# A transformer layer on eight cores: the starts of two weight loads spread out, and the last tile cut in three pieces

**Profile.** The page is one execution under the profiler, slowest core; times in us unless marked ns, Lnnn a source line. Parts: engine busy times, 40 slices in busy tenths (PEclk is TensorE's granted clock), DMA queues, the critical chain, the costliest instruction groups (busy, mean ns, idle before and its releaser), DMA issues.

```text
span 720.2 us, 21977 instructions; the slowest of 8 cores (716.1 to 720.2 us)
## 1 busy us (share of the span) xinstructions
PE 679.9 (94%) x9112; PEld 429.9 (60%) x9112; DVE 264.8 (37%) x612; ACT 600.8 (83%) x603; POOL 125.3 (17%) x163
## 2 busy tenths in 40 slices
PE   2899999999999998999999999999998989999996
PEld 1556765657665765676567656665676555444443
DVE  4843322232233222322332233223321333556563
ACT  3558999999999998999999999999999899354444
POOL 7660000000000010000000000021010121465654
PEclk9999999999999999999999999999999999999999
DMA  8979500111000019110110100040043000335332
GB/s 243 287 107 173 92 2 2 16 16 18 2 16 2 3 18 146 16 17 2 20 27 3 17 1 3 2 169 9 2 60 61 2 2 3 118 120 169 121 117 118
DMA packets 13345, 41.88 MB, mean 58 GB/s; under 512 B 1600, under 2 KB 1728, under 8 KB 13248
## 3 DMA queue, kind: packets, MB, share of 16 engines
q0 software_dynamic: 5904, 15.21, 13.8%
q1 hardware_dynamic: 7056, 25.17, 10.2%
q10 hardware_dynamic: 288, 0.10, 0.1%
HBM read 46.76 MB, written 8.39 MB: 77 GB/s over the span
## 4 chain that ended last, share of the span: by engine, by line
PE 88%; ACT 3%; DVE 3%; issue 3%; DMA 1%; POOL 0%; SPq 0%; DVEq 0%; ACTq 0%; POOLq 0%
PE sc L372 18%; PE pv L400 16%; PE fl L219 14%; PE fl L258 8%; PE sc L523 5%; PE fl L345 4%; PE fl L328 4%; PE sc L466 4%; PE fl L466 3%; PE sc L219 3%; ACT P L384 2%; PE fl L424 2%; DMA aoT<-x 1%; PE pv L523 1%; PE fl L291 1%
## 5 line engine op out<-in xcount | busy, mean ns | idle before, releaser
L384 ACT ACTIVATE P<-sc,cb 128x1024 bf16<-128x1024 f32 x512 | 528.3, 1116 | 30.5 <-PE sc L372 20.5
L400 PEld LDWEIGHTS pv<-v,P 128*128 128x128 bf16 x4096 | 155.0, 97 | 47.3 <-issue 20.0
L400 PE MATMUL pv<-v,P 128*128 128x65 bf16 x4096 | 170.7, 193 | 6.9 <-DVE ao L416 2.6
L372 PE MATMUL sc<-qT,kT 64*128 64x256 bf16 x2048 | 157.7, 272 | 2.5 <-ACT P L384 1.9
L372 PEld LDWEIGHTS sc<-qT,kT 64*128 64x128 bf16 x2048 | 78.5, 94 | 42.2 <-issue 24.3
L534 ACT ACTIVATE S<-S 128x512 f32<-128x512 f32 x32 | 20.1, 629 | 58.1 <-DVE S L530 58.1
L258 PE MATMUL fl<-wv,S 128*128 128x128 bf16 x960 | 63.8, 219 | 1.7 <-DVE g L308 0.4
L258 PEld LDWEIGHTS fl<-wv,S 128*128 128x128 bf16 x960 | 54.1, 98 | 12.1 <-issue 11.6
L219 PE MATMUL fl<-S,wq 128*128 128x512 bf16 x224 | 57.9, 381 | 0.6
L219 PE MATMUL fl<-S,wk 128*128 128x512 bf16 x200 | 51.7, 381 | 1.0 <-DVE aoT L431 0.2
L270 DVE CAST v<-fl 128x512 bf16<-128x512 f32 x29 | 20.1, 691 | 80.1 <-PE fl L258 80.1
(11 more groups left out here) (128 smaller groups left out, 577.1 us busy)
## 6 DMA issues: line engine op xcount, KB each, us to landing
xs<-x SPq DMA_DIRECT2D x22, 512.0 KB, 5.3
out<-S SPq DMA_DIRECT2D x15, 512.0 KB, 2.9
aoT<-x SPq DMA_DIRECT2D x8, 512.0 KB, 10.9
wk<-wqkv POOLq DMA_DIRECT2D x8, 256.0 KB, 9.4
wq<-wqkv POOLq DMA_DIRECT2D x8, 256.0 KB, 4.7
wv<-wqkv POOLq DMA_DIRECT2D x8, 256.0 KB, 5.1
bufA<-w1t POOLq DMA_DIRECT2D x4, 512.0 KB, 12.6
bufB<-w POOLq DMA_DIRECT2D x4, 512.0 KB, 22.8
```

The costliest lines, as they stand in the source:

```text
L372: ins = TE.matmul(sc[s][:, 512 * h + QC * i:512 * h + QC * (i + 1)], kT[p % 2][64 * h:64 * (h + 1), 128 * m:128 * (m + 1)], qT[p % 2][64 * ...
L384: exp_in[t] = s_se.inc(SE.activation(P[t % NPB][:], sc[s][:], AF.Exp, bias=cb[p % 2][:], scale=0.125))
L400: ins = TE.matmul(bank[PV0][:, col:col + 65], P[t % NPB][:, off:off + 128], v[p % 2][:, VW * (2 * m + h):VW * (2 * m + h) + 65], start=(u ...
```

**Timings so far.**

| what | value |
|---|---|
| median of 3 runs | 722.56 us (722.51 to 790.77) |
| the profiled execution's own time | 721.76 us |
| its span, slowest core | 720.2 us (cores 716.1 to 720.2) |
| TensorE matmul busy | 679.9 us (94%) |
| ScalarE busy | 600.8 us (83%) |
| VectorE busy | 264.8 us (37%) |
| GpSimd busy | 125.3 us (17%) |
| chain that ended last | TensorE 88%, ScalarE 3%, VectorE 3%, issue 3%, DMA 1% |

**Computes.**

```python
def attn(x, Wq, Wk, Wv, Wp):          # x: (8, 2048, 1024), 16 heads of 64
    q, k, v = x @ Wq, x @ Wk, x @ Wv  # split into heads
    attn = softmax(einsum('bnhk,bmhk->bhnm', q, k) / sqrt(64))
    out = einsum('bhnm,bmhv->bnhv', attn, v).reshape(B, N, D)
    return x + out @ Wp

def ffn(x, weight, aux1, aux2, bias): # all weights 1024 x 1024
    return tanh(x @ weight @ aux1 @ aux2 + bias)

x = x + attn(layernorm(x), Wq, Wk, Wv, Wp)
x = x + ffn(layernorm(x), weight, aux1, aux2, bias)
```

**Patch.**

`load_big` no longer takes a wait. The quarters of w3 and of wp are put into a queue, and the loop over the steps takes one out at a time: at step 1 of each chunk, and in the last two pairs at steps 1 and 3; GpSimd then waits for the v products of the step before. The last tile no longer goes through `unit_ff`: it is worked in pieces of 512, 256 and 256 columns, and its additions of x1, with their stores, come on VectorE after the bias sums of all three.

```diff
-        def load_big(dst, sems, wn, after):
+        def load_quarter(dst, sems, wn, i, after):
             need(GP, *after)
-            got = []
-            for i in range(4):
-                got.append(sems[i].inc(GP.dma_start(dst[:, 2048 * i:2048 * (i + 1)],
-                                                    big_d[wn][:, 2048 * i:2048 * (i + 1)])))
-            return got
+            return sems[i].inc(GP.dma_start(dst[:, 2048 * i:2048 * (i + 1)], big_d[wn][:, 2048 * i:2048 * (i + 1)]))
+
+        def load_big(dst, sems, wn):
+            return [load_quarter(dst, sems, wn, i, []) for i in range(4)]
+
+        quarters = deque()
...
             if (e, ch) == (NK - 1, 1):
-                fold["w3_in"] = load_big(bufA, d_A, "w3", [fold["w12_mm"]])
+                fold["w3_in"] = []
+                for i in range(4):
+                    quarters.append(lambda t, i=i: fold["w3_in"].append(
+                        load_quarter(bufA, d_A, "w3", i, [fold["w12_mm"], t])))
...
             if (ct, fh) == (NK - 1, 1):
-                fold["wp_in"] = load_big(bufC, d_C, "wp", [fold["w123_mm"]])
+                fold["wp_in"] = []
+                for i in range(4):
+                    quarters.append(lambda t, i=i: fold["wp_in"].append(
+                        load_quarter(bufC, d_C, "wp", i, [fold["w123_mm"], t])))
...
+        def last_tile():
+
+            t = NT - 1
+            sums = []
+
+            def add_and_store(h, c0, w, m):
+                need(VE, m)
+                m = s_ve.inc(VE.tensor_add(h, h, x1_tile(t)[:, c0:c0 + w]))
+                need(SP, m)
+                d_o[t % 3].inc(SP.dma_start(out_d[128 * t:128 * (t + 1), c0:c0 + w], h))
+
+            for c0, w in ((0, 512), (512, 256), (768, 256)):
+                b = next_bank()
+                need(TE, fold["w123_in"], xn2T_in[t])
+                for k in range(NK):
+                    ins = TE.matmul(bank[b][:, 0:w], xn2T[t % 3][:, k, :], B_k[:, k, c0:c0 + w],
+                                    start=(k == 0), stop=(k == NK - 1))
+                ff_mm[t] = s_te.inc(ins)
+                need(VE, ff_mm[t], out_in.get(t - 3), bias_in)
+                h = th[t % 3][:, c0:c0 + w]
+                m = bank_free[b] = s_ve.inc(VE.tensor_add(h, bank[b][:, 0:w], biasb[:, c0:c0 + w]))
+                need(SE, m)
+                m = s_se.inc(SE.activation(h, h, AF.Tanh))
+                sums.append((h, c0, w, m))
+                if c0 == 768:
+                    for args in sums:
+                        add_and_store(*args)
...
-                if t == NT - 1:
-                    need(VE, m)
-                    m = s_ve.inc(VE.tensor_add(h, h, x1_tile(t)[:, 512 * fh:512 * (fh + 1)]))
-                    need(SP, m)
-                    d_o[t % 3].inc(SP.dma_start(out_d[128 * t:128 * (t + 1), 512 * fh:512 * (fh + 1)], h))
-                    return
...
+            if quarters and step % 2 and (step == 1 or p >= NP - 2):
+                quarters.popleft()(pv_mm[t0 - 1])
...
-        for t, fh in ((NT - 2, 1), (NT - 1, 0), (NT - 1, 1)):
-            units.append(unit_ff(t, fh))
+        units.append(unit_ff(NT - 2, 1))
+        units.append(last_tile())
```

More of the change, by code:

```diff
@@ L517, in unit_t2 @@
             yield 0.25
+        def last_tile():
[22 more added lines that the diff above has]
+                        add_and_store(*args)
+            return
+            yield
         def unit_ff(t, fh):
@@ L678, in build_program @@
             w_in[(n, 1)] = load_slice(n, 1)
-        A_in = load_big(bufA, d_A, "w1t", [])
-        B_in = load_big(bufB, d_B, "w2", [])
+        A_in = load_big(bufA, d_A, "w1t")
+        B_in = load_big(bufB, d_B, "w2")
         bias_in = d_b.inc(GP.dma_start(biasb[:], bias_d.partition_broadcast(128)))
```

**Outcome.** New time over old: 0.9964, so close to no change.

| | before | with the change |
|---|---|---|
| median time | 722.56 us (7 runs) | 719.90 us (7 runs, 719.27 to 719.98) |
| ratio | | 0.9964, 95% interval 0.9954 to 0.9974 |
| span of the eight cores in the profiled execution | 716.1 to 720.2 us | 716.1 to 717.5 us |

The ratio is a gain of 2.6 us (1.9 to 3.3 us). 1.2 us were forecast, and 719.9 us lies 0.1 us under the range. In the two profiled executions the quickest core takes 716.1 us in both; the cores behind it have become quicker.

A forecast was written before the change was run, and what follows sets the result against it. Where the first half of the change acts, TensorE's instruction order was taken to set the time, with TensorE and ScalarE nearly full; 722.56 - 1.1 (loads) - 0.1 (tail) = 721.4 us, range 720.0 to 723.0 us.

The forecast's parts named there:

- The reading of the stalls as late instructions: TensorE's "issue" stretches after the w3 and wp bursts, 1.29, 0.61 and 0.37 us, taken for instructions arriving late behind weight traffic.
- the loads' term: Spreading the w3 and wp quarter loads takes about half of TensorE's 2.27 us of "issue" off the path: 1.1 us.
- the spread: Beginning the four quarter loads of w3 and of wp spread out instead of in one burst each; counted on for 1.1 us.
- the tail's term: Last tile: narrower bias sum and tanh save some 0.5 us, but three queued adds and a third store leave at most 0.1 us.
- The feared late landing of wp: Last wp quarter lands at 561 us or more, holding TensorE some 3 us, with ScalarE behind it: 724.5 us.

**Why the prediction was right in its mechanism and too small in its sum.**

**The main cause.** TensorE's own instructions come by DMA in packets of 16 KB, one about every 8 us where little else moves; each is a block of its instruction stream. Before, in the slowest core, a block that was due near 268 us came behind the burst of w3 begun at 265.7 us, at 272.7 us, and TensorE stood for 1.29 us at 273.9 us, 0.61 us at 284.1 us, and 0.37 us near 543.7 us behind the burst of wp. With the change the block comes at 267.8 us, ahead of the traffic, and all three stalls are gone. In all cores of the kernel before, each stall at these three places ended 1.3 to 1.6 us after such a packet had arrived. With both new loads and the old last tile the kernel gained 2.0 us (ratio 0.9973, interval 0.9963 to 0.9983), against 2.6 us (0.9964) for the whole change. That the stalls belong to block borders is shown by a kernel in which 128 idle wait instructions were put at the head of TensorE's stream and nothing else was changed: the stalls left all three old places, one came up 61 matmuls further on, and the kernel was faster by 1.4 us (0.9981, interval 0.9967 to 0.9994).

**The reading of the stalls as late instructions was right.** The prediction guessed it from the word "issue" alone; the instruction packets in the DMA queues of the trace before would have shown it.

**The first failed step: the loads' term, half of 2.27 us.** The prediction added the three stalls of the slowest core to 2.27 us and counted on half of it, 1.1 us, because a quarter still moves its bytes and the first one of w3 still meets three slice loads. Measured was 2.0 us with the two loads alone changed. What counts is whether a block comes too late for TensorE, and at these places none does any more: all three stalls went whole, so there was no reason for a half. Over the eight cores the w3 stage (last product of w1·w2 to first product with w3) fell from 54.0 to 53.1 us and the wp stage (last product with w3 to first output projection) from 28.6 to 28.1 us in the mean. In the core that was slowest before, the w3 stage fell from 55.3 to 53.0 us, and the time is that of the slowest core.

**Why the loads help was half wrong.** The prediction put it on the spread. With w3 begun in one burst at the first of the new dates, 3 us later than before, no stall came and the time was that of the change (0.9976, interval 0.9958 to 0.9994). For w3 the date is enough: the wait for the products of the step before lets the block pass first. For wp, with one burst at the first new date, the stall came back in one core of eight, 0.44 us, and the ratio was 0.9965 (0.9951 to 0.9978). What spreading adds to the date is below what the times can show.

**The second failed step: the tail's term, 0.1 us where it is about 0.6 us.** The prediction let the narrower bias sum and tanh of the last piece save 0.5 us and three adds of 1.6 us behind it cost about as much. The adds took 1.35 us, so from the start of the last bias sum to the end of the last add it is 1.69 us where it was 2.19 us. And it left out what stood in front of the chain. Before, the add of the first half ran on VectorE from 714.65 to 715.34 us, and the last bias sum, 0.96 us after the start of the last matmul, started only when that add was nearly done, at 715.26 us. With all bias sums first, the last one starts 0.38 us after that matmul. Together the last add ends 2.07 us after the start of the last matmul, where it was 3.15 us. From last add to the end it takes 3.3 us against 2.6 us in the mean of the cores, but 2.8 to 2.9 us in three other kernels with the same last tile, so what the third store costs stays open. With only the last tile changed the kernel gained 0.9 us (0.9987, interval 0.9978 to 0.9997); the difference of the change with and without it is 0.6 us.

**The feared late landing of wp did not come.** The prediction had the last quarter begin at about 548 us and land at about 555 us, against a first use at 558.2 us. It began at 544.5 us and had landed at 550.5 us, and the first use came at 555.3 us.

**What stays open.** How the 2.0 us of the loads divide between w3 and wp. With w3 alone spread the time moved by nothing that can be told from zero (0.9998, interval 0.9985 to 1.001), though in the profiled execution its stage was as short as in the full change. Over all executions the mean core gained 0.3 us with it (0 to 0.7 us), and 1.2 us with both loads; the wp load was not spread alone. In the profiled execution with w3 alone spread, two cores lost 1.7 us to a stall of the same kind at about 80 us, behind the loads of w1 and w2 and those begun after them, whose dates no kernel here changes. That such stalls decide which core is the slowest, and so hide a part of the gain, fits; it was not tried.

**What to carry to other kernels.**

A stretch in which TensorE waits for nothing, always at the same matmul in several cores, is worth a look at the instruction packets in the DMA queues: if one is missing from its beat and weight traffic is there instead, try to begin the load a few us later, just after the packet has passed, before cutting it into pieces. At the end of a kernel look at what stands ahead of the last chain on its in-order engine, not only at the chain. And for a metric of the slowest core, sum the stalls of the slow cores and not of the mean one: with both loads changed the mean core gained 1.2 us, the slowest 2.2 us.

**What the runs showed of the hardware that I had not expected.**

- Adding 128 instructions that do nothing made an otherwise unchanged kernel 0.2% faster (0.9981, interval 0.9967 to 0.9994), by moving the block borders against the bursts.
- The same block came late in all eight cores of the kernel before. Where its packet started at 271.4 to 273.7 us it cost 0.7 to 1.3 us of standstill; where it started at 269.4 to 270.4 us it cost nothing at that place. A stall ended 1.3 to 1.6 us after its packet had arrived.
- The loads of w1 and w2 begun at about 42 us, and those queued behind them, left stalls of 0.57 to 1.74 us at about 80 us in two or three cores each, before the change, with it, and with w3 spread alone. There too each ended 1.3 to 1.5 us after a packet had arrived.
